# A counter of exponentials as one more wait ahead of each record scatter

**Profiler page.** One profiled execution on the slowest core, in us unless ns is written; L12 is line 12 of the kernel. 1 busy time (PEld: TensorE's weight loads), 2 busy tenths in 40 slices (PEclk: granted clock), 3 DMA queues, 4 the chain that ended last, 5 costly groups with the idle time before them and its releaser, 6 DMA issues.

```text
span 609.5 us, 8680 instructions
## 1 busy us (share of the span) xinstructions
PE 422.2 (69%) x2948; PEld 201.2 (33%) x2948; DVE 348.9 (57%) x1133; ACT 381.2 (63%) x515; POOL 376.3 (62%) x401
## 2 busy tenths in 40 slices
PE   4799799899898998998997974354056655665100
PEld 4343234233233332332332312243045544544000
DVE  5422568778778686796783555864024444343075
ACT  2588899999999999999999972013012222221046
POOL 3000000777777777777777777777708888888655
PEclk9699999999999999999999995567556677567555
DMA  3699991201001000000000000000055656534497
GB/s 100 174 221 274 237 239 52 72 25 34 7 11 26 5 22 6 6 21 6 3 20 6 2 20 2 20 1 2 1 156 83 90 88 96 78 35 38 69 299 214
DMA packets 83123, 43.64 MB, mean 72 GB/s; under 512 B 13319, under 2 KB 82707, under 8 KB 83072
## 3 DMA queue, kind: packets, MB, share of 16 engines
q1 hardware_dynamic: 61568, 36.18, 23.7%
q0 software_dynamic: 21504, 6.81, 9.9%
HBM read 21.27 MB, written 44.40 MB: 108 GB/s over the span
## 4 chain that ended last, share of the span: by engine, by line
PE 34%; ACT 22%; POOL 15%; DVE 13%; issue 11%; DMA 4%; SPq 0%; ACTq 0%; DVEq 0%; POOLq 0%
POOL records L495 14%; ACT large L891 13%; PE PV L665 8%; PE S L651 6%; PE M L803 5%; PE S L788 4%; PE M L569 2%; PE PV L675 2%; ACT OT L876 2%; PE M L557 2%; DMA records<-rec,index 2%; ACT LR L869 1%; PE PV L797 1%; DVE AK L1447 1%; DVE X L1438 1%
## 5 line engine op out<-in xcount | busy, mean ns | idle before, releaser
L495 POOL DMA_INDIRECT records<-rec,index x256 | 255.2, 997 | 180.6 <-DVE index L1300 101.5
L891 ACT ACTIVATE large<-S,shift_now 128x1024 f32<-128x1024 f32 x256 | 275.4, 1122 | 23.3 <-PE S L651 22.0
L665 PE MATMUL PV<-large,V 128*9 128x512 f32 x1024 | 134.8, 599 | 0.7 <-DVE O L1040 0.4
L513 POOL DMA_INDIRECT sums<-centred,target x64 | 99.2, 1550 | 34.8 <-DVE centred L1467 18.9
L651 PE MATMUL S<-LR 64*128 64x512 bf16 x512 | 100.7, 392 | 21.1 <-ACT large L891 18.3
L651 PEld LDWEIGHTS S<-LR 64*128 64x128 bf16 x512 | 24.7, 93 | 159.5 <-ACT large L891 111.0
L964 ACT ACTIVATE X<-S 128x256 f32<-128x256 f32 x16 | 6.1, 383 | 79.5 <-PE S L788 79.5
L1157 DVE COPY LR<-M 128x1024 bf16<-128x1024 bf16 x42 | 28.7, 683 | 18.1 <-PE M L569 18.1
L803 PE MATMUL M<-large,AK 128*128 128x256 f32 x64 | 28.8, 598 | 9.5 <-DVE AK L1447 9.5
L779 PE MATMUL S<-ident,X 128*128 128x128 f32 x64 | 15.8, 397 | 24.5 <-DMA X<-records 24.5
L788 PEld LDWEIGHTS S<-large,AK 128*128 128x128 f32 x128 | 30.3, 327 | 3.5 <-ACT AK L956 1.1
(11 more groups left out here) (183 smaller groups left out, 690.2 us busy)
## 6 DMA issues: line engine op xcount, KB each, us to landing
records<-blank SPq DMA_DIRECT2D x1, 6176.0 KB, 32.5
X<-records SPq DMA_DIRECT2D x16, 386.0 KB, 3.6
large<-sums SPq DMA_DIRECT2D x24, 256.0 KB, 4.3
sums<-blank SPq DMA_DIRECT2D x2, 2112.0 KB
large<-L_ffn_w_dram SPq DMA_DIRECT2D x2, 2048.0 KB, 19.2
records<-rec,index POOLq DMA_INDIRECT x256, 2.1
X<-L_attn_x_dram SPq DMA_DIRECT2D x8, 256.0 KB, 2.8
sums<-Z SPq DMA_DIRECT2D x8, 256.0 KB
```

What stands on the lines that cost most here:

```text
L495: pool.indirect_dma_start(records, bass.IndirectOffsetOnAxis(ap=index[:, i * TOP + k:i * TOP + k + 1], axis=0), rec[:, i, :], None, bounds ...
L513: pool.indirect_dma_start(sums[n % SUMS], bass.IndirectOffsetOnAxis(ap=target[:, u, i:i + 1], axis=0), ye[:, u, i, :], None, bounds_check= ...
L665: mm = pe.matmul(PV[g % 2][32 * i:32 * i + VCOLS, :], V[:, 2 * c + k, QUAD * g + i, :], E[:, u % 2, i, k, :], start=c == 0 and k == 0, sto ...
L891: nc.scalar.activation(E[:, u % 2, 2 * (i // 2):2 * (i // 2) + 2, i % 2, :], S[:, 2 * (n % 2):2 * (n % 2) + 2, :], ACT.Exp, bias=shift_now ...
```

**Old kernel.**

| what | value |
|---|---|
| median of 3 runs | 609.78 us (609.44 to 609.84) |
| profiled execution, its own time | 611.73 us |
| span of the profile | 609.5 us |
| TensorE busy | 422.2 us (69%) |
| ScalarE busy | 381.2 us (63%) |
| GpSimd busy | 376.3 us (62%) |
| VectorE busy | 348.9 us (57%) |
| record scatters in the chain that ended last | 14% of the span |

**Task.**

```python
x = _layernorm(x + _L0_attn_ref(x), axis=-1)      # 16 heads of 8; softmax(xc @ xc.T) @ x
x = _layernorm(x + _L0_ffn_ref(x, gate_weight, e_bias, w1, w2, w3, shared...), axis=-1)

# in _L0_ffn_ref: 64 experts, the 8 best of each token, at most 128 tokens in an expert
xe = jnp.zeros((E, CAP, H)).at[sorted_e, pos].set(tok_sorted, mode='drop')
h = silu(jnp.einsum('ech,efh->ecf', xe, w1)) * jnp.einsum('ech,efh->ecf', xe, w3)
ye = jnp.einsum('ecf,ehf->ech', h, w2)
# each row goes back to its token with its weight, and the shared expert is added
```

**Modification.** Ahead of its wait for the landing, scatter n of run p also waits until exp_done has reached 32(p+1) + 26 + n, that is, until 26 + n exponentials have ended since batch p+1 began, but never more than the 256 that there are. Where that number is no higher than that of the scatter before, no wait is put in. So runs 0 to 5 get 32 waits each, run 6 gets 7 (250 to 256), and run 7 gets none.

```diff
+FIRST_AT = 26
...
+        def exps_for(p, n):
+
+            return min((p + 1) * CHUNKS + FIRST_AT + n, BATCHES * CHUNKS)
+
...
                     for k in range(TOP):
                         n = i * TOP + k
+                        if exps_for(p, n) > exps_for(p, n - 1):
+                            wait(pool, exp_done, exps_for(p, n))
                         landed = scattered[p % 2][n % AHEAD]
                         wait(pool, landed, scatters_before(p, n % AHEAD) + 16 * (n // AHEAD))
                         pool.indirect_dma_start(
```

**After the run.** Run time went up by 0.85%.

| | median | lowest to highest |
|---|---|---|
| before | 609.04 us (10 runs) | 608.0 to 609.93 |
| with the change | 614.37 us (10 runs) | 611.72 to 616.6 |

The ratio is 1.0085, with a 95% interval of 1.0067 to 1.0103: slower by 5.3 us, where no difference was forecast.

A forecast was written before the change was run, and what follows sets the result against it. GpSimd's scatters were taken to set the end. No added wait binds, spacing gains nothing and fulfilled waits cost nothing visible, so the sum is about zero: 609.8 us, in a range of 608.8 to 612.5.

The forecast's parts named there:

- What bounds the kernel: GpSimd's scatters from 317.21 us (start of run 5) to 440.62 set the end; a microsecond lost there is lost.
- Whether the added wait holds anything: GpSimd's later scatters: exponentials end before they are asked for, smallest margin 2.4 us; no wait binds.
- the stretch that it read: GpSimd's later scatters, where ends of exponentials were compared with scatter starts; smallest margin 2.4 us, at the scatter started at 314.95.
- The price of a fulfilled wait: Gaps before GpSimd's scatters: 0.305 us with two waits or one, so the second wait costs nothing visible.
- The other side: GpSimd: 0.06 us per fulfilled wait, 2.3 us in the last 39, about as much earlier; about 614 us, slower 0.21.
- spacing: Spacing of GpSimd's scatters by the added waits: already there, so nothing gets faster; chance of faster 0.10.

The follow-up runs named there:

- run 0: Not a follow-up run: the first group of GpSimd's scatters within the kernel; the change gives it 32 waits; no separate kernel time.
- run 5: Not a follow-up run: a group of GpSimd's scatters within the kernel, starting at 317.21 us before the change, which gives it 32 waits.
- run 3: Not a follow-up run: a group of GpSimd's scatters within the kernel; the change gives it 32 waits; its scatter 17 has the 2.41 us stall.

**Why the prediction was wrong.**

**What bounds the kernel.** The prediction said that GpSimd's scatters set the end, and that a microsecond lost in the last runs is lost at the end. That was right. The last scatter started 4.8 us later with the change, the span grew by 4.5 us, and from the last scatter to the end both kernels take about 169 us.

**Whether the added wait holds anything.** It said that no exponential is late, with a smallest margin of 2.4 us in the stretch that it read. That was right as well: with the change each scatter with an added wait starts at least 3.8 us after its exponential. With every added wait set to a single exponential, long past, nothing is paced, and the kernel still took 615.34 us, 1.0111 times the kernel before (1.0091 to 1.0131).

**The price of a fulfilled wait.** This step failed. The prediction compared mean gaps, 0.305 us before scatters with one wait and 0.305 us before scatters with two, and concluded that a second wait is free, so that the change costs about nothing. Both means are of gaps for which the profile names no releaser, with 0.3 us as the longest, so a wait that held could not show in them. For a wait that is fulfilled when it is reached, the conclusion holds: the median gap before a scatter is 0.305 us before, with the change and with the exchanged order. But the step took it that only fulfilled waits are concerned, and did not ask which of the two waits keeps its place in the scatter instruction, and what the other one costs when it is not fulfilled. The landing wait sometimes is not, as the waits of GpSimd in the kernel before showed, in a row that the prediction left out (us in total, times, longest us):

```profile
POOL records L495 <- DMA records<-rec,index: 5.0, 10, 0.8
```

**The main cause.** The added wait took the landing wait's place. The scatter instruction now carries the wait for the exponential, which had ended at least 3.8 us earlier, and the landing of the scatter three places earlier is awaited by a semaphore instruction in front of it. When that landing is late, the scatter starts 0.754 us after it instead of 0.266 us. So a landing that left a gap before costs 0.49 us more, and landings that are less late leave a gap too: the shortest landing with a gap behind it took 3.70 us before and 3.22 us with the change. There are 12 gaps with 6.65 us together instead of 7 with 1.84 us. Two experiments show it. With the order of the two waits exchanged, and nothing else, the landing is back in the scatter instruction, the scatter starts 0.266 us after it, and the kernel took 608.56 us instead of 614.37, 0.9988 times the kernel before (0.9974 to 1.0003). With four scatters in flight instead of three the landing is awaited one scatter later and leaves no gap, and the changed kernel took 608.13 us (0.9979, 0.9963 to 0.9995), as the kernel before with four in flight did (608.02 us).

Why a scatter behind a separate semaphore instruction starts 0.49 us later, the traces do not show; they show that it does.

**The sum.** Late landings cost 6.65 - 1.84 = 4.81 us more. A stall of 2.41 us came before scatter 17 of run 3 (scatters counted from 0). The 1.15 us that GpSimd waited for indices before were used up. That makes 6.07 us; the first scatter was 1.2 us earlier in this execution, which leaves 4.87, and the last scatter is 4.80 us later.

**The other side, as the prediction put it.** It named about 614 us for a price of 0.06 us for each fulfilled wait. The time is what came, but by luck, for the mechanism is another: the kernel with the exchanged order has the same 189 additional instructions and lost nothing. The loss is made of thirteen gaps of 0.4 to 2.7 us, and nearly all other gaps stayed at 0.30 us.

**Why spacing gained nothing.** The added waits held nothing, so nothing was spaced. There was little to space, too, for the runs already filled the time from one index to the next: with four in flight, where no landing leaves a gap, the gaps before an index are 0.6 to 1.1 us long, and 0.3 us of that stands before every scatter anyway.

**What stays open.** The stall in run 3 is 2.41 of the 6.07 us, and it has no releaser in the trace: the landing wait ended 3.03 us before the scatter started, its exponential long before, and no instruction fetch is recorded in between. It came at the same scatter, with the same 3.03 us, in the kernel whose added waits ask for one exponential, and not with the exchanged order, which has as many instructions. So the experiments, with one trace for each kernel, point to the order of the waits for it too; its mechanism was not settled.

**What to carry to other kernels.**

Here waits that were always fulfilled cost 5.3 us, since they pushed another wait, one that sometimes does hold, out of the scatter instruction and into a semaphore instruction in front of it, from which a late landing took 0.754 us to the start instead of 0.266 us. Before adding a wait, look up which wait the instruction will carry afterwards, and put the one that is last to be fulfilled there: here that was only a matter of the order of two lines, since of two waits the one written first stayed in the scatter instruction (the exponential in 192 scatters with the change, the landing in 244 with the exchanged order). And where a mean gap of an engine seems to show that something is free, look at the few long gaps too, since the stage may be decided by them.

**What the runs showed of the hardware.**

In the trace a scatter tells its landing by 16 signals: 250 of the 256 scatters of the kernel before have all 16 on record. A landing is late mostly because one of them is. For scatter 2 of run 0 in the kernel before, 15 signals came 2.18 to 2.37 us after its start, and the last at 4.06 us. In the 7 late landings that left a gap before, the last signal came at 3.70 to 4.08 us and the one ahead of it at 2.08 to 2.37 us; in the 12 with the change, at 3.22 to 4.12 us and at 2.06 to 2.76 us.

All these late landings came with an instruction fetch, as a packet is called here that the profile lists under the kind "instruction" (29 packets and 0.48 MB on queue 8 in the page of before). The scatter behind the gap starts 2.4 to 3.4 us after a fetch of 16 KB began, as the trace's records of the packets show. There are 20 such fetches in the stretch of the scatters in either kernel, so 7 of 20 and 12 of 20 left a gap. The other fetches have their late landing too: in the traces of all six kernels of this case, each of the 20 fetches runs beside a scatter that lands more than 2.6 us after its start, where the median is 2.1 us. With the fetches set 6 to 12 us earlier or later on paper, only 1 to 10 of the 20 would. Not every landing that late has a fetch beside it: 33 of 43 have one before, and 29 of 39 with the change. So that a fetch delays the signal is argued from this coincidence; no run took the fetches away. If the late landings are the fetches' doing, the gaps that they cause add up to 1.84 us before and 6.65 us with the change.

The profile's releaser of a gap was the wrong one here where a scatter had two waits. "ACT large" stands at five of the 12 late gaps of the changed kernel, though the exponentials that those scatters ask for had ended 6.6 to 8.9 us before they started; only the times of the landings themselves showed what ended the gaps.
